# Rotary parts of Q: added by VectorE before the transpose, or by TensorE in the transpose

## What was changed

The sum `q_sum` and its semaphore are taken out. `q_turn` waits for the rotary products themselves, and for each head it transposes `q_cos` and then `q_rot` into the same PSUM columns, the second accumulating on the first: 8 transposes in a group in place of 4. The division of the probabilities by their sum is on ScalarE (`normalise`) before and after.

```diff
-            def q_sum(g):
-                dve.wait_ge(q_part_done, 2 * g + 2)
-                dve.wait_ge(*read_out(("q", g, 0)))
-                nc.vector.tensor_tensor(q_cos[:], q_cos[:], q_rot[:], ALU.add).then_inc(q_sum_done, 1)
...
-            q_sum(0)
...
-                q_sum(g + 1)
...
                 acc = open_bank(unit)
                 if g == 0:
                     pe.wait_ge(ident_done, 1)
-                pe.wait_ge(q_sum_done, g + 1)
+                pe.wait_ge(q_part_done, 2 * g + 2)
+                pe.wait_ge(*read_out(("q", g, 0)))
                 for r in range(REP):
-                    last = nc.tensor.transpose(acc[:, r * P:(r + 1) * P], q_cos[:, r * HD:(r + 1) * HD], ident[:])
+                    heads = slice(r * HD, (r + 1) * HD)
+                    nc.tensor.matmul(acc[:, r * P:(r + 1) * P], q_cos[:, heads], ident[:], start=r == 0, stop=False,
+                                     is_transpose=True)
+                    last = nc.tensor.matmul(acc[:, r * P:(r + 1) * P], q_rot[:, heads], ident[:], start=False,
+                                            stop=r == REP - 1, is_transpose=True)
                 last.then_inc(x_done, 1)
```

More of the change, by code:

```diff
@@ L312, in layer_kernel @@
         k_lo_done = [sem(f"k_lo_done{h}") for h in range(2)]
-        q_part_done, q_sum_done = sem("q_part_done"), sem("q_sum_done")
+        q_part_done = sem("q_part_done")
         q_hi_done, v_hi_done, pt_hi_done, o_hi_done = sem("q_hi_done"), sem("v_hi_done"), sem("pt_hi_done"), sem("o_hi_done")
```

## The program it belongs to

```
q, k, v = (x @ wq), (x @ wk), (x @ wv)           # in heads
q = q * cos + rotate_half(q) * sin
k = k * cos + rotate_half(k) * sin
att = softmax(causal(q @ k.T / sqrt(128)))
x = layernorm(x + (att @ v) @ wo)
nx = rmsnorm(x) * ln_w
x = layernorm(x + (silu(nx @ gate_w.T) * (nx @ up_w.T)) @ down_w.T)
```

## Where the time went without the edit

| | |
|---|---|
| time, median of 3 | 286.85 us (284.71 to 295.52) |
| the profiled execution's own time | 285.14 us |
| its span on the slowest core | 283.3 us (cores 277.2 to 283.3 us) |
| TensorE (PE) busy | 253.2 us, 89%, 1407 matmuls |
| VectorE (DVE) busy | 201.2 us, 71%, 297 instructions |
| ScalarE (ACT) busy | 189.3 us, 67% |
| GpSimd (POOL) busy | 169.0 us, 60% |
| granted TensorE clock, the two dies | 0.986 and 0.978 |

### One profiled run, no edit

One profiled execution on the slowest core, in us unless ns is written; L12 is line 12 of the kernel. 1 busy time (PEld: TensorE's weight loads), 2 busy tenths in 40 slices (PEclk: granted clock), 3 DMA queues, 4 the chain that ended last, 5 costly groups with the idle time before them and its releaser, 6 DMA issues.

```text
span 283.3 us, 4153 instructions; the slowest of 8 cores (277.2 to 283.3 us)
## 1 busy us (share of the span) xinstructions
PE 253.2 (89%) x1407; PEld 220.0 (78%) x1407; DVE 201.2 (71%) x297; ACT 189.3 (67%) x295; POOL 169.0 (60%) x96
## 2 busy tenths in 40 slices
PE   7896699799989989998999999899959679997992
PEld 7674688698778879877988887798848568885881
DVE  1567869956986694689668667947998244788953
ACT  3654847588668967895885889577873776843430
POOL 0222917388919665983967498467887099382300
PEclk9999989999999999999999999999997979999998
DMA  6996243723573356437525753665497138668300
GB/s 164 299 307 232 74 130 70 212 88 81 121 253 101 90 138 273 123 80 228 186 60 116 298 142 80 161 242 173 112 306 247 61 114 252 230 186 296 113 0 37
DMA packets 27668, 45.88 MB, mean 162 GB/s; under 512 B 6656, under 2 KB 17792, under 8 KB 27648
## 3 DMA queue, kind: packets, MB, share of 16 engines
q1 hardware_dynamic: 27648, 45.63, 53.7%
HBM read 36.18 MB, written 0.26 MB: 129 GB/s over the span
## 4 chain that ended last, share of the span: by engine, by line
DMA 23%; DVE 18%; issue 17%; PE 13%; ACT 12%; POOL 9%; SPq 7%; ACTq 0%; POOLq 0%; DVEq 0%
DMA raw<-wq_items_in 8%; DVE probs L747 6%; DMA raw<-wv_items_in 5%; SPq L424 5%; DVE S L731 4%; POOL k_rot L470 4%; DMA probs<-mask_in 4%; ACT probs L535 4%; ACT probs L528 3%; DMA sink<-wo_items_in 3%; DMA raw<-xt_items_in 2%; POOL wo_lo L463 2%; PE Y L970 2%; PE Y L972 2%; PE Y L971 2%
## 5 line engine op out<-in xcount | busy, mean ns | idle before, releaser
L463 POOL TENSOR_TENSOR wq_lo<-raw,wq_hi 128x1024 fp32r<-128x1024 f32 x17 | 41.5, 2456 | 35.5 <-ACT wq_hi L518 19.1
L747 DVE STREAM_TRANSPOSE probs<-probs 128x256 f32<-128x256 f32 (+3 forms) x28 | 37.5, 1352 | 12.2 <-ACT probs L535 12.2
L970 PE MATMUL X<-wv_hi,xT_hi 128*128 128x256 f32 x128 | 36.7, 286 | 1.4 <-DVE V_lo L772 1.4
L528 ACT ACTIVATE probs<-S,neg_max 128x256 f32<-128x256 f32 (+3 forms) x32 | 25.2, 790 | 18.1 <-DVE neg_max L731 18.1
L971 PE MATMUL X<-wv_lo,xT_hi 128*128 128x256 f32 x128 | 36.2, 283 | 0.0
L972 PE MATMUL X<-wv_hi,xT_lo 128*128 128x256 f32 x128 | 36.2, 283 | 0.0
L470 POOL TENSOR_TENSOR k_rot<-k_rot,sink 128x512 f32<-128x512 f32 x16 | 20.8, 1300 | 25.7 <-ACT k_rot L546 21.3
L463 POOL TENSOR_TENSOR wo_lo<-raw,wo_hi 128x1024 fp32r<-128x1024 f32 x14 | 34.4, 2479 | 0.0
L970 PEld LDWEIGHTS X<-wv_hi,xT_hi 128*128 128x128 f32 x128 | 24.5, 191 | 3.8 <-DVE V_lo L772 3.0
L970 PE MATMUL X<-xT_hi,wk_hi 128*128 128x512 f32 x64 | 25.3, 395 | 2.3 <-DVE xT_lo L723 1.2
L970 PE MATMUL S<-K_hi,Q_hi 128*128 128x512 f32 (+2 forms) x48 | 19.1, 397 | 8.6 <-DVE K_lo L388 6.1
(11 more groups left out here) (188 smaller groups left out, 740.5 us busy)
## 6 DMA issues: line engine op xcount, KB each, us to landing
raw<-f_items_in SPq DMA_DIRECT2D x17, 512.0 KB, 4.6
raw<-wq_items_in SPq DMA_DIRECT2D x15, 512.0 KB, 6.1
raw<-wo_items_in SPq DMA_DIRECT2D x15, 512.0 KB, 6.9
PT_lo<-probs SPq DMA_DIRECT2D x28, 128.0 KB, 2.7
PT_lo<-probs SPq DMA_DIRECT2D x28, 96.0 KB, 2.4
raw<-wk_items_in SPq DMA_DIRECT2D x8, 256.0 KB, 2.9
raw<-xt_items_in SPq DMA_DIRECT2D x4, 512.0 KB, 8.6
raw<-wv_items_in SPq DMA_DIRECT2D x4, 512.0 KB, 7.2
```

What stands on the lines that cost most here:

```text
L463: nc.gpsimd.tensor_tensor(item_place(item, 1), item_view(item), item_place(item, 0).bitcast(F32), ALU.subtract).then_inc(w_lo_pool, 1)
L528: nc.scalar.activation(in_halves(p_cols(g, u), u), score_view(S[:, score_no(g, u) % 2], u), ACT.Exp, bias=neg_max[:, at:at + 1], scale=-1. ...
L747: nc.vector.transpose(turned.rearrange("p (b k i) -> p k b i", b=P // Q32, i=Q32), p_cols(g, u).rearrange("p (k i b) -> p k b i", b=P // Q ...
L970: nc.tensor.matmul(acc, ah, bh, start=start, stop=False)
```

## Forecast, written ahead of the run

TensorE, 89% busy between about 50 and 205 us, was taken to have least to spare. Transposes 3.8 less wait 4.0 gave -0.2 us, VectorE's earlier work another 0.5 us off: 285.7 us forecast, range 283.0 to 288.2.

## Measured

The kernel now needs 0.84% less time.

The changed kernel takes 284.96 us (median of 21; 283.07 to 290.58) against 286.91 us (median of 21) of the kernel before. The ratio is 0.9916, with a 95% interval of 0.9888 to 0.9945: 0.84% of 286.91, or 2.4 us less, and within 2%. The profiled execution took 284.96 us; its cores span 276.2 to 283.2 us, the two dies' clocks are both 0.982. They show where time went.

What follows compares the result with a forecast made beforehand.

Steps and rivals of the forecast that it cites:

- Four more transposes cost 0.48 us a group, 3.8 us in all: Transposes of Q on TensorE: 32 added, following each other at 0.12 us, 3.8 us in all over eight groups.
- The path to slower: Transposes of Q: accumulating ones don't overlap, 2.2 us for eight, +8.4 us, about 294 us; slower by over 2%: 0.06.
- The wait for the sum is worth 4.0 us: At the transposes of Q, TensorE waited for the sum 5 times out of 8; removing it saves 4.0 us.
- the group that was read: Group around 128 us: sum from 128.85 for 1.48 us, first transpose at 130.47 after 0.78 us of idling.
- VectorE's freed 10 us buys nothing off TensorE's path: Eight sums removed from VectorE, median 1430 ns, some 10 us; time off TensorE's path buys nothing.
- The wait for K_lo hangs on the rest of the K chain: TensorE's wait for K_lo, 6.1 us in 2, hangs mostly on the rest of the K chain.
- The 0.5 us put down for all that VectorE brings forward: Gain from k_sum, V_lo and Q_lo coming earlier on VectorE, shortening TensorE's waits: another 0.5 us.

## Review

### Why the verdict held and the sum behind it did not

The forecast was 285.7 us and no change over 2%, and 284.96 us came, a gain of 0.84%. The range and the verdict held; the reason given for them did not, so the nearness of the number is in part luck. The number is not even what its terms give: 286.85 - 0.2 - 0.5 is 286.15 us, and nothing in the forecast stands for the other 0.45 us.

**The main cause** of the 2.4 us lies in the last group, on VectorE's chain from the rotary products of Q to K_lo, the low part of K, for which TensorE waits ahead of that group's scores. The sum stood in this chain. On each of the eight cores of the kernel before, GpSimd's subtraction on a feed-forward weight slowed one or two operations of the chain (it caught them): the sum itself on four cores, so that the projection behind the transposes of Q started 2.03 to 2.29 us after the last product of V in place of 0.48; the sum of the second half of K (k_cos) on three; and on the slowest core PT_lo, the low part of the turned probabilities, and then K_lo. In the changed kernel it caught the k_cos sum alone, on all 16 cores of two profiled executions. What TensorE loses there, this stretch and the wait for K_lo together, falls from 3.00 us in the mean of the cores and 4.31 us on the slowest to 1.99 us and at most 2.52 us (1.61 and 2.22 us in the second execution). The time from that last product of V to the last matmul falls with it, from 70.1 us in the mean and 72.1 us on the worst core to 69.1 and 69.6 us. In a later comparison, on one chip, it is 70.5 and 73.1 us in the kernel before with one wait more (GpSimd's subtraction on Wq held until VectorE has K_lo; 1.0035 of before), and 68.5 and 69.0 us in the changed kernel. Ahead of that point the profiles show no such gain: from the same place in the second group to it, 154.6 us before and 154.7 us after, in the later comparison 155.4 and 155.0 us.

Timeline of one of the four cores of the kernel before on which the sum was caught, with GpSimd's subtraction on a feed-forward weight (held in V's place by then):

```profile
200.84 2.37 POOL L463 TENSOR_TENSOR V_lo<-raw,V_hi 128x1024 fp32r<-128x1024 f32 x1 [1.13 <-ACT V_hi L518]
200.91 2.85 DVE L800 TENSOR_TENSOR q_cos<-q_cos,q_rot 128x512 f32<-128x512 f32 x1
...
203.91 0.63 PE L1023 MATMUL X<-ident,q_cos 128*128 128x128 f32 x4 [1.62 <-DVE q_cos L800]
```

The sum takes 2.85 us, where it takes 0.69 us by itself, and TensorE idles 1.62 us for it. Timeline of the slowest core of the kernel before:

```profile
205.31 0.69 DVE L763 TENSOR_TENSOR k_cos<-k_cos,k_rot 128x512 f32<-128x512 f32 x1
205.40 2.87 POOL L463 TENSOR_TENSOR V_lo<-raw,V_hi 128x1024 fp32r<-128x1024 f32 x1 [0.64 <-ACT V_hi L518]
205.92 3.17 DVE L391 TENSOR_TENSOR PT_lo<-PT_lo,PT_hi 128x768 fp32r<-128x768 f32 x1
...
209.61 2.36 POOL L463 TENSOR_TENSOR V_lo<-raw,V_hi 128x1024 fp32r<-128x1024 f32 x1 [1.34 <-ACT V_hi L518]
210.20 2.31 DVE L388 TENSOR_TENSOR K_lo<-k_cos,K_hi 128x512 fp32r<-128x512 f32 x1
...
212.77 0.77 PE L970 MATMUL S<-K_hi,Q_hi 128*128 128x512 f32 x1 [3.67 <-DVE K_lo L388]
```

Its stretches (us, busy time and instructions of PE, PEld, DVE, ACT, POOL, then the granted clock, the DMA share, GB/s):

```profile
210.00:213.00 3.00, 0.23 (x1) 0.26 (x2) 3.00 (x3) 1.53 (x2) 3.00 (x2) 0.88 0.99 308
213.00:219.00 6.00, 6.00 (x24) 5.12 (x25) 5.10 (x6) 1.95 (x4) 5.08 (x2) 0.78 0.68 243
```

And the slowest core of the changed kernel, timeline and stretches:

```profile
205.92 2.41 POOL L463 TENSOR_TENSOR V_lo<-raw,V_hi 128x1024 fp32r<-128x1024 f32 x1
206.68 2.20 DVE L763 TENSOR_TENSOR k_cos<-k_cos,k_rot 128x512 f32<-128x512 f32 x1
208.80 0.94 DVE L391 TENSOR_TENSOR PT_lo<-PT_lo,PT_hi 128x768 fp32r<-128x768 f32 x1
...
211.27 0.68 DVE L388 TENSOR_TENSOR K_lo<-k_cos,K_hi 128x512 fp32r<-128x512 f32 x1
...
212.21 0.47 PE L963 MATMUL S<-K_hi,Q_hi 128*128 128x512 f32 x1 [0.35 <-DVE K_lo L388]
...
212.49 2.86 POOL L463 TENSOR_TENSOR V_lo<-raw,V_hi 128x1024 fp32r<-128x1024 f32 x1 [4.16 <-ACT V_hi L518]
```

```profile
210.00:213.00 3.00, 2.65 (x13) 1.88 (x12) 2.93 (x4) 3.00 (x5) 0.51 (x1) 1.00 1.02 401
213.00:219.00 6.00, 6.00 (x36) 5.53 (x35) 2.62 (x7) 5.11 (x8) 6.00 (x3) 1.00 0.80 283
```

On the slowest core of before, the k_cos sum (205.31) slips in 0.09 us ahead of GpSimd. Then the next operation with both inputs in SBUF, PT_lo, is caught: 3.17 us in place of 0.94. And K_lo is caught by GpSimd's next subtraction: 2.31 us in place of 0.68. TensorE idles 3.67 us, and its clock falls to a mean of 0.78 over the 6 us that follow. On the slowest core of the changed kernel VectorE starts that same k_cos sum 0.76 us behind GpSimd: it is caught itself (2.20 us), but only it. ScalarE then gets to the next feed-forward weight later, so GpSimd's second subtraction comes at 212.49, when K_lo is already done; TensorE waits 0.35 us and keeps its clock. Counted from the end of the projection the wait is 0.51 us here and 0.78 to 1.60 us on the other seven cores. Over all kernels and cores the order decides: wherever the k_cos sum started 0.02 to 0.54 us ahead of GpSimd, PT_lo and K_lo were both caught (on 1 of 8 cores before, on 2 of 8 with GpSimd held at Wq, on 6 of 8 of the kernel whose transposes don't wait for the sum, on 1 of 8 of that kernel with GpSimd held, on 4 of 8 of the changed kernel without the transposes of the sin part, on none of 16 changed). Where the k_cos sum was caught in full, the stretch and the wait together are 2.90 or 2.91 us on three cores before and 2.07 to 2.52 us on four after: 0.4 to 0.8 us less, about the 0.61 us by which the sum had put off the k_cos sum. What sets the order was not isolated. Ahead of that subtraction GpSimd waits 0.62 to 1.13 us for ScalarE on every core of the kernel before, and on none of the changed kernel's first profiled execution (at most 0.46 us in the second), so it starts earlier against VectorE's chain. How long VectorE waits for Q doesn't settle it: 0.78 us on the changed kernel's slowest core and none on the slowest of before, but 0.78 us on five others of before as well.

The steps of the prediction, one by one:

- **Four more transposes cost 0.48 us a group, 3.8 us in all.** As a length this was right: they follow each other at 0.11 us, and the stretch without a wait rose from 0.48 to 0.91 us. As a price it was wrong. The kernel before with every transpose doubled, still waiting for the sum, took 0.9949 of before (0.9899 to 0.9999), although its stretches were 2.7 us longer; in the mean of the eight cores it took 0.7 us more, where 3.8 us had been put down. The path to slower, that accumulating transposes do not overlap, did not come: they overlap as the others do.
- **The wait for the sum is worth 4.0 us.** That term was undersized and overvalued at once. The sum takes 0.69 us by itself; in the last seven groups of the eight cores 47 of 56 sums ran into an operation of GpSimd and took 0.85 to 2.86 us (1.48 us in the group that was read, with GpSimd 0.38 us ahead), which the forecast took for the sum's own length. The profile charged 0.78 us in the group that was read, while the stretch was 1.44 - 0.48 = 0.96 us too long; over seven groups and eight cores the wait lengthened the stretches by 9.11 - 7 x 0.48 = 5.75 us. The Trainium skill, page "Perfetto Trace Analysis", section "Tensor Engine Instruction (MATMUL, LD_WEIGHTS)", says that a matmul's end is estimated; the trace agrees, a product shown with 0.28 us is followed by the next after 0.12 us, so idle time counted from such an end is too short. But with the wait left out alone (the sum kept, its result unread, and the sin part left out of the scores), and the stretches shortened by 5.6 us, the kernel took 1.0084 of before: TensorE came sooner to its next wait for VectorE, 3.46 us in the mean of the cores ahead of the last group's scores in place of 1.67. This is the step that failed: a wait's length was taken for its price.
- **VectorE's freed 10 us buys nothing off TensorE's path.** VectorE is not off the path. With the sum put back into an unread buffer, 10 of 39 low parts of K in the middle groups were caught by a subtraction on Wq and the kernel took 1.0021. With GpSimd held off the low part of K as well it took 0.995, the changed kernel beside it 0.9943: by itself the freed time bought nothing that the slowest core shows, and 0.9 us in the mean of the eight cores. Nor did all of the freed time come forward: the next operation of the same kind inherited the collision, the k_cos sum taking up to 1.77 us in place of 0.69 in the middle groups.
- **The wait for K_lo hangs on the rest of the K chain.** Here the forecast looked past the cause: the sum stood in that chain. On the slowest core the longest wait for K_lo was 3.7 us, ahead of the last group's scores; the changed kernel's slowest core waits 0.35 us there. The 0.5 us put down for all that VectorE brings forward was too little: the loss at the last group alone fell by 1.0 us in the mean of the cores (3.00 to 1.99 us).

What stays open. How much of the 2.4 us the last group carries is not fixed: the two pairs of profiles give 1.0 and 2.0 us there in the mean of the cores, one profiled execution of a kernel each, while the mean span of the eight cores fell by 1.8 us in the later comparison (282.2 to 280.4 us). Nor did the stretches shortened in the middle groups show in the time of these groups; other waits of TensorE took that up, and which was not isolated. No kernel was run in which only the feed-forward subtraction was moved away from VectorE's last group, and none in which GpSimd was held off the sum, which might win the time with the sum in place.

### What to carry to other kernels

Where two engines keep each other waiting by turns, the length of a wait isn't its price: take it away alone, and look where the engine waits next, before counting it as gain. For a metric that is the slowest core, compare the cores at the same point of the program, and take it ahead of every place where the loss can land: here the same collision held four cores at the transposes of Q and four at the scores, and on one of these it became two, by a lead of 0.09 us. An operation of VectorE with both inputs in SBUF, just ahead of what TensorE waits for, is worth checking for more than one length in the trace; a wait on GpSimd's side, ahead of its subtraction on Wq, paid where the low part of K had two lengths (1.0021 to 0.995) and not where it had one (1.0035).

### What the runs showed of the hardware

- VectorE's subtraction of two SBUF operands, 128x512, took 0.67 to 0.69 us by itself, and 2.87 to 2.88 us whenever GpSimd's subtraction on Wq (128x1024, 2.4 us by itself) had started 0.08 to 0.68 us before it; in those pairs nothing lay between. What stays the same over other GpSimd operations and starts is the end: 418 VectorE operations with two SBUF operands of this size, from 45 to 225 us in the profiles of eight kernels, were drawn out to 0.81 to 2.93 us beside a GpSimd operation in progress or just begun, and each ended 0.54 to 0.56 us after that one. GpSimd loses too: with the sum put back, two of its subtractions on Wq took 5.31 us in place of 4.75. The Trainium skill, page "SBUF — State Buffer", section "Who interferes with whom", says that a VectorE instruction with two SBUF inputs contends with a GpSimd one that reads SBUF, and that whoever starts first holds the port while the other is blocked. The trace agrees, by these ends and by what is not hit: O_lo, of the same size but with one input in PSUM, took 0.68 to 0.71 us in each of 45 cases of the kernel before in which GpSimd was already at work.
- Transposes in fp32 that accumulate onto the same PSUM columns follow every 0.11 us, as do those onto new columns.
- TensorE's granted clock was 0.50, its lower level of 1.2 GHz, for 6 us behind a wait of 3.63 us in the kernel whose transposes don't wait for the sum; at the same place of the program it was 0.78 in the mean of 6 us behind 3.67 us in the kernel before, and stayed at 1.00 behind 0.35 us in the changed one.
